# Loading x and the first skip rows, and making the first 20 gate sums, in the drain of the first edge pass

### What is the reference?

```python
h = relu(layernorm(x))
q, k, v, skip = h @ Wq + bq, h @ Wk + bk, h @ Wv + bv, h @ Ws + bs
a = sum(q[src] * k[dst], per head) / sqrt(32)
agg = segment_sum(v[src] * segment_softmax(a, dst), dst)          # 212500 edges, 12500 nodes
g = sigmoid(concat([skip, agg, skip - agg]) @ Wg + bg)
rst = prelu(layernorm(g * skip + (1 - g) * agg))
x = x + rst
# then a second attention layer on relu(layernorm(x)), with W_src, W_dst, W_edge and attn_* per head
```

### Which lines change?

In the drain of the first pass SyncE loads x, all 100 tiles, and the skip rows of the first 20, in pieces of 8 tiles, each as soon as the messages out of that ring slot have been made. The two Wg columns are loaded at the start of the first pass and VectorE subtracts them there. TensorE makes the gate sums of the first 20 tiles at step 3 of the drain, once 20 groups before the end have been stored in SUM. The update loses these loads and sums; it starts TensorE with the transposes of quad 0, and its first load is the skip rows of chunk 1.

```diff
--- before.py
+++ after.py
@@ -103,6 +103,7 @@
...
         ident = sb("ident", [P, P])
+        wg_agg, early = sb("wg_agg", [P, 2])[:, :], 5 * GT
         z_skip, b_v = sb("z_skip", [P, NT])[:, :], sb("b_v", [P, 1])[:, :]
...
@@ -560,8 +561,10 @@
...
             s_xe = sems(f"{name}_xe", 4) if layer == 1 else None
-            s_back = sem(f"{name}_back") if layer == 1 else None
-            assert layer == 0 or (slot_width % D == 0 and slot_width * RING >= NT * D)
+            s_back, s_diff = sem(f"{name}_back"), sem(f"{name}_diff")
+            assert slot_width % D == 0 and slot_width * RING >= (NT + (0 if layer else early)) * D
+            OPEN = RING + 4
+            assert n_nodes - (OPEN - 1) * GE >= early * P
             LAG_MSG = BLK + (4 if layer == 0 else 5)
...
@@ -570,6 +573,9 @@
...
                     sp.wait_ge(s_zero, 1)
+                    if layer == 0:
+                        for k in range(2):
+                            sp.dma_start(wg_agg[:, k:k + 1], A["Wg"][(k + 1) * D:(k + 2) * D, :]).then_inc(s_prep, 16)
                     if layer == 1:
...
@@ -586,10 +592,21 @@
...

+                    def rows_for_update(i):
+                        per, loads = slot_width // D, 0
+                        x, skips = (t.rearrange("(t p) d -> p t d", p=P) for t in (A["x"], ks_table[:, D:2 * D]))
+                        for k in range(-(-(NT + early) // per)):
+                            done(sp, s_msg, i, k - RING)
+                            for a, b, to, of in ((0, NT, X, x), (NT, NT + early, SKIP.rearrange("p (t d) -> p t d", d=D), skips)):
+                                lo, hi = max(a, k * per), min(b, (k + 1) * per)
+                                if lo < hi:
+                                    sp.dma_start(to[:, lo - a:hi - a, :], of[:, lo - a:hi - a, :]).then_inc(s_back, 16)
+                                    loads += 1
+                        sp.wait_ge(s_back, loads * 16)
+
                     def step_sp(i, valid):
                         if not valid(0):
-                            if layer == 1:
-                                rows_for_finish(i)
+                            (rows_for_finish if layer == 1 else rows_for_update)(i)
                             return
...
@@ -725,6 +742,15 @@
...

+                    def early_gate_sums(i):
+
+
+                        done(pe, s_hotT, i, -1)
+                        done(pe, s_evac, i, -OPEN)
+                        pe.wait_ge(s_diff, 1)
+                        for t in range(early):
+                            nc.tensor.matmul(psum[0][:, t:t + 1], SUM[:, t * P:(t + 1) * P], wg_agg[:, 0:1], start=True, stop=True)
+
                     def step_pe(i, valid):
...
@@ -734,6 +760,8 @@
...
                                 rows(i, k // BLK - 1, False)
+                            if layer == 0 and k == 3 and not valid(k):
+                                early_gate_sums(i)
                             if k % BLK == LAG_MSG - BLK and valid(k - LAG_MSG):
...
@@ -823,6 +851,9 @@
...
                     dve.wait_ge(s_zero, 1)
+                    if layer == 0:
+                        dve.wait_ge(s_prep, 2 * 16)
+                        v.tensor_tensor(wg_agg[:, 0:1], wg_agg[:, 0:1], wg_agg[:, 1:2], ALU.subtract).then_inc(s_diff, 1)
                     if layer == 1:
...
@@ -1051,12 +1082,12 @@
...
             AHEAD = CQ + 1
-            assert Q % CQ == 0 and CH >= 2
+            assert Q % CQ == 0 and CH >= 2 and n == early
             carve = Carve()
...
             w_plain, blockdiag = ([carve(w) for _ in range(2)] for w in (D, H))
-            wg_agg, gamma, beta = carve(2), carve(D), carve(D)
+            gamma, beta = carve(D), carve(D)
             alpha, bg = carve(1), carve(1)
...
@@ -1076,8 +1107,8 @@
...

-            s_w, s_wg, s_zero, s_heads, s_we, s_ready, s_diff = (sem(f"u_{x}") for x in ("w", "wg", "zero", "heads", "we", "ready", "diff"))
-            s_skip, s_xin = sems("u_skip", CH), sems("u_xin", CH)
+            s_w, s_wg, s_zero, s_heads, s_we, s_ready = (sem(f"u_{x}") for x in ("w", "wg", "zero", "heads", "we", "ready"))
+            s_skip = sems("u_skip", CH)
             s_zmm, s_z, s_exp, s_gate, s_link = (sem(f"u_{x}") for x in ("zmm", "z", "exp", "gate", "link"))
...
@@ -1096,14 +1127,11 @@
...
                         sp.dma_start(to, of.partition_broadcast(P)).then_inc(s_wg, 16)
-                    for k in range(2):
-                        sp.dma_start(wg_agg[:, k:k + 1], A["Wg"][(k + 1) * D:(k + 2) * D, :]).then_inc(s_wg, 16)

...
                         sp.dma_start(t3(skip)[:, tiles(c), :], ks_table[:, D:2 * D].rearrange("(t p) d -> p t d", p=P)[:, tiles(c), :]).then_inc(s_skip[c], 16)
-                        sp.dma_start(X[:, tiles(c), :], A["x"].rearrange("(t p) d -> p t d", p=P)[:, tiles(c), :]).then_inc(s_xin[c], 16)
-
-                    load(0)
+
+                    load(1)
                     for k, w in enumerate(("W_src", "W_dst")):
...
@@ -1111,7 +1139,7 @@
...
                             sp.dma_start(blockdiag[k][h * HD:(h + 1) * HD, h:h + 1], A[w][h:h + 1, :].rearrange("a d -> d a")).then_inc(s_heads, 16)
-                    for c in range(1, CH):
+                    for c in range(2, CH):
                         load(c)
...
@@ -1140,7 +1168,6 @@
...
                     def onto_x(q):
-                        pool.wait_ge(s_xin[q // CQ], 16)
                         pool.wait_ge(s_prelu, q + 1)
...
@@ -1155,7 +1182,7 @@
...

-                    pool.wait_ge(s_wg, 6 * 16)
+                    pool.wait_ge(s_wg, 4 * 16)
                     for tick in ticks():
...
@@ -1198,15 +1225,15 @@
...

-                    pe.wait_ge(s_diff, 1)
-                    for q in range(AHEAD):
+                    sums_to_rows(0)
+                    for q in range(CQ, AHEAD):
                         gate_sums(q)
...
                     for tick in ticks():
-                        if live(tick):
+                        if tick and live(tick):
                             sums_to_rows(tick)
...
@@ -1279,7 +1306,7 @@
...
                         ts = tiles(c)
-                        dve.wait_ge(s_zmm, (c + 1) * CQ)
+                        wait(dve, s_zmm, c * CQ)
                         v.scalar_tensor_tensor(z[:, ts], z_skip[:, ts], bg, ps_z[:, ts], ALU.add, ALU.add).then_inc(s_z, 1)
...
@@ -1290,7 +1317,8 @@
...
                     def gated(q):
-                        dve.wait_ge(s_skip[q // CQ], 16)
+                        if q >= CQ:
+                            dve.wait_ge(s_skip[q // CQ], 16)
                         dve.wait_ge(s_part, (q + 1) * GT)
...
@@ -1331,8 +1359,7 @@
...
                     last.then_inc(s_zero, 1)
-                    dve.wait_ge(s_wg, 6 * 16)
-                    v.tensor_tensor(wg_agg[:, 0:1], wg_agg[:, 0:1], wg_agg[:, 1:2], ALU.subtract).then_inc(s_diff, 1)
+                    dve.wait_ge(s_wg, 4 * 16)
                     gate_logits(0)
...
```

### What does the profiler show before the change?

How to read it: one execution, slowest core, us unless ns; L and a number is a source line. 1 busy time by engine, 2 the same in 40 slices (tenths; PEclk the granted TensorE clock), 3 DMA queues, 4 the chain that set the end, 5 groups by cost and what they waited for, 6 DMA issues and landing times. The chain is left out here.

```text
span 4716.5 us, 98748 instructions
## 1 busy us (share of the span) xinstructions
PE 3415.2 (72%) x24187; PEld 3054.5 (65%) x24188; DVE 3155.2 (67%) x9084; ACT 1942.5 (41%) x4119; POOL 3271.2 (69%) x3467
## 2 busy tenths in 40 slices
PE   5666666666666666666656888888888888888886
PEld 3455565556556655665654777777777777777776
DVE  6356666666666666666582677777777777777777
ACT  3233333333333333333464444444444444444442
POOL 1377777777777777777255777777777777777772
PEclk8778887887777787778667899999999999999998
DMA  7755555565656565555515555555555555555555
GB/s 216 223 167 168 167 166 168 168 169 167 168 166 169 168 169 167 168 168 168 147 49 122 124 117 121 118 118 121 120 119 120 120 118 118 120 119 119 120 118 141
DMA packets 917420, 681.14 MB, mean 144 GB/s; under 512 B 436669, under 2 KB 764210, under 8 KB 917043
## 3 DMA queue, kind: packets, MB, share of 16 engines
q1 hardware_dynamic: 784235, 349.61, 29.0%
q0 software_dynamic: 133120, 330.78, 27.2%
HBM read 628.06 MB, written 51.80 MB: 144 GB/s over the span
## 5 line engine op out<-in xcount | busy, mean ns | idle before, releaser
L640 POOL DMA_INDIRECT ARENA<-hs_table,ARENA x1664 | 1581.8, 951 | 518.1 <-issue 483.7
L640 POOL DMA_INDIRECT ARENA<-qv_table,ARENA x1664 | 1578.1, 948 | 515.2 <-issue 489.7
L724 PE MATMUL banks<-ARENA 128*128 128x128 f32 x9984 | 1529.6, 311 | 483.7 <-ACT SUM L786 367.8
L724 PEld LDWEIGHTS banks<-ARENA 128*128 128x128 f32 x9984 | 1389.1, 220 | 564.9 <-issue 563.4
L884 DVE TENSOR_TENSOR ARENA<-ARENA,banks 128x512 f32<-128x512 f32 (+1 forms) x832 | 785.0, 944 | 3.1 <-issue 1.0
L853 DVE TENSOR_TENSOR ARENA<-ARENA,banks 128x512 f32<-128x512 f32 x416 | 285.8, 687 | 712.8 <-DMA ARENA<-qv_table,ARENA 597.1
L757 ACT ACTIVATE ARENA<-banks 128x512 f32<-128x512 f32 (+1 forms) x832 | 494.4, 594 | 642.9 <-PE banks L661 550.1
L786 ACT ACTIVATE SUM<-banks,b_v 128x512 f32 x416 | 286.2, 688 | 1030.0 <-DVE ARENA L897 1030.0
L677 PE MATMUL banks<-ARENA 128*128 128x132 f32 x3328 | 644.2, 327 | 0.0
L670 PEld LDWEIGHTS banks<-ARENA 128*128 128x128 f32 x3328 | 577.6, 247 | 56.7 <-issue 23.3
L670 PE MATMUL banks<-ARENA 128*128 128x128 f32 x3328 | 576.1, 331 | 16.9 <-DVE ARENA L853 10.3
(11 more groups left out here) (181 smaller groups left out, 3237.8 us busy)
## 6 DMA issues: line engine op xcount, KB each, us to landing
ARENA<-ks_table SPq DMA_DIRECT2D x1664, 64.0 KB
ARENA<-in_xe_T SPq DMA_DIRECT2D x416, 256.0 KB
ARENA<-qv_table,ARENA POOLq DMA_INDIRECT x1664
ARENA<-flag_table SPq DMA_DIRECT2D x416, 64.0 KB
ARENA<-hs_table,ARENA POOLq DMA_INDIRECT x1664
ARENA<-ed_table SPq DMA_DIRECT2D x1664, 3.0 KB
qv_table<-ARENA SPq DMA_DIRECT2D x50, 256.0 KB, 4.1
ks_table<-ARENA SPq DMA_DIRECT2D x25, 512.0 KB, 4.3
```

The lines of the kernel that those rows point to most:

```text
L640: pool.indirect_dma_start(out=ring[k][:, j * width:j * width + row], out_offset=None, in_=table, in_offset=bass.IndirectOffsetOnAxis(ap=in ...
L724: last = nc.tensor.matmul(at, tile(msg[r % 2], j * S + s), tile(onehot[r % 2], j), start=j == 0, stop=j == GT - 1, skip_group_check=True)
```

### How long did it take before?

| what | before |
|---|---|
| median time, 3 runs | 4719.53 us (4717.87 to 4721.39) |
| the profiled execution's own time | 4718.33 us |
| its span | 4716.5 us |
| TensorE busy (PE) | 3415.2 us, 72% |
| VectorE busy (DVE) | 3155.2 us, 67% |
| ScalarE busy (ACT) | 1942.5 us, 41% |
| GpSimd busy (POOL) | 3271.2 us, 69% |
| mean DMA rate over the span | 144 GB/s |
| drain of the first pass, from the last gather issued to the last sum | 2268 to 2301 us |
| first issue of the update | 2302.85 us |
| first gated quad on VectorE | 2322.61 us |

### Did it help?

About level: a run takes 0.29% more time than it did.

The changed kernel takes 4733.01 us (9 runs, 4727.20 to 4737.30) against 4718.93 us for the kernel before beside it (9 runs, 4716.66 to 4721.39). The ratio is 1.0029, 95% interval 1.0021 to 1.0038: slower by about 14 us, where 5 us less was forecast.

A forecast was written before the change was run, and what follows sets the result against it. The prediction took the update's opening to be bound by queued loads and the quads behind it by TensorE at a low clock. Opening -7.5, early sums +1 and late rows +1.5 gave -5 us: 4714.5 us, range 4708.5 to 4720.0.

The forecast's parts named there:

- The issues run through, some 7 us, and 7.5 us reach the end: Update's opening: without x load, Wg loads and first gate matmuls, issues shorten some 7 us; 7 to 8 us reach the end.
- the quads neither catch up nor fall back: Update behind its opening: TensorE, busy 33.23 of 35 us at clock 0.50, paces the quads, so the opening's gain is kept.
- 1 us for the early sums: Drain: 40 added matmuls take some 4.5 us at the aggregate's clock and fit about 5 us of TensorE idle; 1 counted.
- up to 4 us for this clock: Drain: at the 0.5 clock level the 40 added matmuls take 8.69 us and push the tail by up to 4 us.
- About 1.5 us for the late rows: End of the drain: x and skip chunks behind the late messages take 1.9 us each, ending about 1.5 us past the old end.
- the end of the pass's main loop as untouched: First edge pass: the change leaves its main loop and that loop's end as they were, so no time was booked there.
- a delay of the last gathers by the x pieces as a rival: First pass's end: x chunks delay it by 4 us; with +5 for low-clock sums, 4721 us; no chance of its own.

### Why was the prediction wrong?

**The main cause: an 8-byte slide of two tables.** The change took a two-column buffer out of the update's memory ahead of gamma and beta. Since then both tables start at a multiple of 16 bytes, as the node rows do that the same GpSimd operation reads as its other input. GpSimd's gamma multiply takes 1285 ns in place of 1100, its beta add 1335 in place of 1162, 25 of each. With the two columns put back the kernel went from 1.0029 of the time before to 1.0005. With only the order of the three buffers changed in the kernel before, so that the two tables lie 8 bytes earlier, it went to 1.0021. These two kernels agree on 10 to 11 of the 14 us. The prediction had no term for it at all: it read what the diff does to work, order and loads, and not what it does to addresses, though the line that carves gamma stands in the diff.

The slower operations alone add 25 x (185 + 173) ns = 9.0 us to GpSimd, and they lie on the path. Counted from the update's opening, VectorE's gated sums of quad 1 to quad 7 start 4.1 us sooner than before. From quad 8 on they stand in VectorE's program behind a PReLU that waits for GpSimd's beta add: there the lead is 2.7 us, at quad 16 it is 0.3, and at quad 24 they are 4.0 us late. VectorE pays too: its gated sum, which reads two inputs from SBUF, went from a mean of 434 to 479 ns while its statistics, which read one, stayed at 277 and 276 ns. The Trainium skill, "SBUF — State Buffer", section "Who interferes with whom", says that a VectorE instruction with two SBUF inputs contends with a GpSimd instruction that reads SBUF; by that rule a longer GpSimd operation holds VectorE up for longer, and the trace agrees: with the columns put back the gated sum took 432 ns again. One step of VectorE does not follow the tables: the minimum and multiply of the PReLU took 693 ns before, 790 in the changed kernel and still 778 with the columns put back; no run separates what makes it slower.

**"The issues run through, some 7 us, and 7.5 us reach the end": wrong in its size.** The change took the x load, two small Wg loads and the first gate sums out of the update's opening, and this step booked what the issues ahead of the head vectors lose by it. It put the 4.28 us that W_src_T took to issue down to the x load ahead of it. With the x load gone, and only the skip rows ahead, W_src_T took 4.46 us. The head product came 3.2 us sooner after the opening (13.3 against 16.5), quad 1's transposes 4.0 us sooner and GpSimd's start 4.1 us sooner. With the tables back in place the whole update was 2.4 us shorter than before (239.2 against 241.6 us), a third of the forecast. That the quads neither catch up nor fall back held until the last quad but one, whose products came 4.1 us sooner. The last quad's came 1.9 us sooner: TensorE made the products of the last two quads in 7.40 us at a granted clock of 0.58, where it took 4.57 us at 1.00 before. In the changed kernel, too, 2.2 of the 11.3 us that the update lost came at this last quad.

**"1 us for the early sums": too small in this profile.** The gate sums moved into the drain (20 matmuls, 40 records) took 8.53 us at a granted clock of 0.50 (the 1.2 GHz level), and the last sum of the drain came 3.3 us later; the forecast had named up to 4 us for this clock. It rested on the aggregate ahead, which ran at the high level in the kernel before (1.24 us) and at the low one in the changed kernel (2.02 us). The changed kernel with the tables put back showed the same 8.53 us. With the sums alone moved into the drain the same matmuls took 5.84 us at a mixed clock, and the drain was as long as before. What made the clock differ between these executions stays open.

**"About 1.5 us for the late rows": right in the combined kernel, low alone.** SyncE may not open the update before the x and skip rows have landed. The update opened 3.3 us after the last sum where it was 1.4 before, which is 1.9 us. With the loads alone moved into the drain, where no sums delay the rest of it, it was 5.2 us, or 3.8 more. The prediction also took the end of the pass's main loop as untouched, with a delay of the last gathers by the x pieces as a rival. They are delayed, though by less than the 4 us feared: from the issue of the last gather to VectorE's product on its rows it took 5.3 to 5.6 us in the three kernels that load x in the drain, and 4.4 to 4.6 us in the five that do not.

**The rest of the sum.** With the tables back in place, the drain cost 5.5 us from the last gather's issue (40.8 against 35.4) and the update gave 2.4, net about +3; measured was a ratio of 1.0005 (about +2 us), an interval that holds zero. So the idea itself is worth nothing here that can be measured, in either direction: with the columns back, the loads alone gave 1.0008 (0.9998 to 1.0017), the sums alone 1.0000 (0.9990 to 1.0009). It moves a wait of the update into the drain, where its last piece can't land before the last messages have left the ring.

### What carries over to other kernels?

When a buffer is added to or taken out of a packed memory, everything behind it moves: keep the old addresses with a filler, or give the small tables a place of their own, before the change itself is judged. If an engine's operation gets slower at the same shape and count, compare the addresses of its inputs first; a one-line kernel that moves nothing but them settles it. And before the time of a long issue is booked as gained, ask whether it falls with the load that goes or comes as well from one that stays: here W_src_T took 4.46 us to issue behind the skip rows alone, 4.28 behind skip rows and x. And count a drain from its last load's issue, or what new loads do to that one stays hidden.

### What did the runs show of the hardware?

A GpSimd multiply or add of 128 x 512 float32 with both inputs in SBUF, one of them a 128-element row repeated four times, depends on where that row starts, counted here in bytes from a place that is a whole number of 64 bytes away from the other input. Starts at 4 and 8 bytes gave means of 1109 and 1100 ns for the multiply, 8 bytes 1162 ns for the add. Starts at 0 and 32 gave 1278 to 1300 ns for the multiply, 0 and 16 gave 1332 to 1337 ns for the add. The means hold waits too; the shortest of each group says it more plainly: 1086 to 1090 ns at 4 and 8 bytes, 1260 to 1262 ns at 0, 16 and 32, for multiply and add alike. The add onto x, whose two inputs both start at 0 and neither of which is repeated, took 1256 ns or more, 1266 to 1271 ns in the mean, in every kernel. The Trainium skill, "Advanced Engine Details and Errata", section "SBUF Cachelines", states lines of 16 bytes and a penalty for an access that goes to another line. The period of 16 bytes agrees with it. What makes the slow places slow isn't shown. A start at 12 bytes and a moved first input weren't tried, so it stays open whether the row's own place or its place relative to the other input counts.

A load of W_src_T of 64 KB took 4.3 to 4.6 us to issue in all eight kernels, whether the 1.3 MB skip load stood right ahead of it or the x load in between.
